# Gated attention block: the first projections between the transposes of x, and a later wait for the gates

## The edit

TensorE's first projection of q goes behind the transposes of blocks 4, 5 and 6 in thirds, each with its own waits (before: in halves behind blocks 7 and 8). The gate projection ab 0 goes behind blocks 7 and 8, k behind 9 and 10, ab 1 behind 11 and 12, ab 2 behind 13 and 14 (before: behind block 15). ScalarE copies out ab 0 after block 9 and ab 1 after block 14. GpSimd's wait for the finished gates moves from ahead of all steps to the first product that reads the gates.

```diff
--- before.py
+++ after.py
@@ -419,7 +419,6 @@
             nc.gpsimd.memset(sq_sum[:, :], 0.0).then_inc(cleared, 1)
             split_lo("z", 0)
             pool.wait_ge(const_in, 16)
-            pool.wait_ge(gate_done, 2)
             pool.wait_ge(cleared, 6)
 
             def step(h, g):
@@ -442,6 +441,8 @@
                                             rq_parts[:, blocks, 0, :].bitcast(fp32), ALU.subtract
                                             ).then_inc(rq_done, 1)
                     wait(pool, gates_done, c - 3)
+                    if is_start(h, g - 1):
+                        pool.wait_ge(gate_done, 2)
                     nc.gpsimd.tensor_tensor(
                         gate_k[:, g1, :, :], gate0[:, blocks, bass.ds(h1 * LAGS, LAGS)],
                         rnorm[:, g1 % 2, BC:2 * BC][:, :, None].broadcast_to([P, BC, LAGS]),
@@ -503,9 +504,10 @@
                     n = "qkv"[b // 3]
                     act.wait_ge(raw_in[n], 16)
                     nc.scalar.activation(w_hi[n][:, :, :], raw[n][:, :, :], ACT.Copy).then_inc(whi_done[n], 1)
-                if b == 3 * BC:
+                if b == 2 * BC + 1:
                     ab_out(0)
-            ab_out(1)
+                if b == 3 * BC + 2:
+                    ab_out(1)
             act.wait_ge(small_in, 16 * 5)
             act.wait_ge(cleared, 6)
 
@@ -774,20 +776,34 @@
                     last.then_inc(proj_done[n], 1)
 
             pe.wait_ge(const_in, 16)
+            def first_q(terms):
+                if terms[0] == 0:
+                    pe.wait_ge(hi_done, BC)
+                    pe.wait_ge(whi_done["q"], 1)
+                elif terms[0] == KT:
+                    pe.wait_ge(wlo_done["q"], 1)
+                else:
+                    pe.wait_ge(lo_done, BC)
+                for i in terms:
+                    w, part = ((w_hi, x_hi), (w_lo, x_hi), (w_hi, x_lo))[i // KT]
+                    last = nc.tensor.matmul(bank_qv[:, :], w["q"][:, i % KT, :], part[:, i % KT, cols(0)],
+                                            start=(i == 0), stop=(i == TERMS - 1))
+                if terms[-1] == TERMS - 1:
+                    last.then_inc(proj_done["q"], 1)
+
+            early, late = range(TERMS // 2), range(TERMS // 2, TERMS)
             for b in range(NB):
                 turn_x(b)
-                half = range((b + 1) % 2 * TERMS // 2, ((b + 1) % 2 + 1) * TERMS // 2)
-                at = (b + 1) // 2
-                if at == BC:
-                    pe.wait_ge(lo_done, BC)
-                    project("q", bank_qv, 0, 0, 0, half)
-                elif at == BC + 1:
-                    project_ab(0, half)
-                elif at == BC + 2:
-                    project("k", bank_kz, 0, 0, 0, half)
-                elif at == BC + 3:
-                    project_ab(1, half)
-            project_ab(2)
+                if BC <= b < BC + 3:
+                    first_q(range((b - BC) * KT, (b - BC + 1) * KT))
+                elif b in (BC + 3, BC + 4):
+                    project_ab(0, early if b == BC + 3 else late)
+                elif b in (BC + 5, BC + 6):
+                    project("k", bank_kz, 0, 0, 0, early if b == BC + 5 else late)
+                elif b in (BC + 7, BC + 8):
+                    project_ab(1, early if b == BC + 7 else late)
+                elif b in (BC + 9, BC + 10):
+                    project_ab(2, early if b == BC + 9 else late)
             project_ab(3)
             pe.wait_ge(cleared, 6)
 
```

## The computation

```python
xn = layernorm(x)                                   # x is 1 x 2048 x 512
q, k, v = (silu(xn @ W) for W in (Wq, Wk, Wv))      # 16 heads of 128
z, a, b = xn @ Wz, xn @ Wa, xn @ Wb                 # a, b: one value per head
q, k, v = (causal depthwise conv, 4 taps)(q, k, v)
q, k = rope(q), rope(k);  q, k = q/|q|, k/|k|
for s in range(4):                                  # four lags
    attn = sum_d(q * lag(k, s)) / sqrt(128)
    out += attn * sigmoid(lag(a, s) * b) * lag(v, s)
out = out * rsqrt(mean(out^2) + 1e-6) * norm_w * silu(z)
g = silu(relu(xn @ sign(up).T * up_scale) @ sign(down).T * down_scale * output_scale)
return x + (out @ Wout) * g
```

## The kernel as it stood

| | |
|---|---|
| median of 3 runs | 1412.47 us (1412.08 to 1413.2) |
| the profiled execution | 1413.44 us, span 1411.6 us |
| TensorE (PE) busy | 1377.4 us, 98% |
| VectorE (DVE) busy | 1025.6 us, 73% |
| ScalarE (ACT) busy | 733.3 us, 52% |
| GpSimd (POOL) busy | 417.2 us, 30% |
| TensorE from 100 to 900 us | 800 of 800 us busy, granted clock 1.00 |
| TensorE from 0 to 20 us | 7.78 us busy |

### Its profile

One profiled execution on the slowest core, in us unless ns is written; L12 is line 12 of the kernel. 1 busy time (PEld: TensorE's weight loads), 2 busy tenths in 40 slices (PEclk: granted clock), 3 DMA queues, 4 the chain that ended last, 5 costly groups with the idle time before them and its releaser, 6 DMA issues. The chain is left out here.

```text
span 1411.6 us, 23209 instructions
## 1 busy us (share of the span) xinstructions
PE 1377.4 (98%) x7048; PEld 1164.4 (82%) x7048; DVE 1025.6 (73%) x1597; ACT 733.3 (52%) x2146; POOL 417.2 (30%) x504
## 2 busy tenths in 40 slices
PE   6999999999999999999999999998899999999998
PEld 4778888888888888888888888886788888888886
DVE  7889999999999999999999999995113322234442
ACT  5655655556655556555565655553554444332221
POOL 6142443434434344444444444432000000000001
PEclk9999999999999999999999999999899999999999
DMA  9123333433344333443334333332431101065454
GB/s 303 38 70 88 90 83 97 99 87 89 79 100 102 75 97 74 104 97 78 93 74 111 89 82 89 82 83 72 137 120 53 45 22 45 25 185 171 142 170 157
DMA packets 103962, 137.60 MB, mean 97 GB/s; under 512 B 11248, under 2 KB 48112, under 8 KB 103664
## 3 DMA queue, kind: packets, MB, share of 16 engines
q1 hardware_dynamic: 94704, 120.28, 29.6%
q0 software_dynamic: 9216, 16.78, 7.0%
HBM read 61.53 MB, written 25.17 MB: 61 GB/s over the span
## 5 line engine op out<-in xcount | busy, mean ns | idle before, releaser
L431 POOL TENSOR_TENSOR rnorm<-norms,neg_half 128x8 f32<-128x8 f32 x64 | 126.2, 1971 | 366.4 <-DVE norms L663 366.4
L556 ACT ACTIVATE bank<-bank 128x128 f32<-128x128 f32 x512 | 133.7, 261 | 86.3 <-PE bank L829 86.3
L638 DVE SCALAR_TENSOR_TENSOR y_v<-u_v,cw_v,y_v 128x512 f32<-128x512 f32 x192 | 172.7, 899 | 6.8
L638 DVE SCALAR_TENSOR_TENSOR y_k<-u_k,cw_k,y_k 128x512 f32<-128x512 f32 x192 | 159.7, 832 | 16.5 <-ACT y_k L536 9.5
L1141 DVE TENSOR_TENSOR hid_lo<-relu,hid_hi 128x512 fp32r<-128x512 f32 x64 | 44.3, 693 | 172.3 <-ACT hid_hi L1087 172.3
L638 DVE SCALAR_TENSOR_TENSOR y_q<-u_q,cw_q,y_q 128x512 f32<-128x512 f32 x192 | 144.2, 751 | 30.0 <-ACT y_q L536 22.3
L1059 POOL TENSOR_TENSOR g_buf<-g_buf,up_raw 128x512 f32<-128x512 f32 x3 | 3.8, 1278 | 402.7 <-DVE g_buf L1162 402.7
L1182 DVE TENSOR_TENSOR hid_lo<-o_raw,hid_hi 128x512 fp32r<-128x512 f32 x64 | 44.3, 692 | 101.4 <-ACT hid_hi L1107 101.4
L1083 ACT ACTIVATE relu<-bank,us_sb 128x512 f32<-128x512 f32 x64 | 44.1, 689 | 121.7 <-PE bank L1222 121.7
L1107 ACT ACTIVATE hid_hi<-o_raw 128x512 fp32r<-128x512 f32 x64 | 40.5, 633 | 121.8 <-PE bank L1252 116.8
L1237 PE MATMUL bank<-down_sign,hid_hi 128*128 128x512 f32 x256 | 99.8, 390 | 0.9 <-DVE hid_lo L1141 0.9
(11 more groups left out here) (173 smaller groups left out, 3560.9 us busy)
## 6 DMA issues: line engine op xcount, KB each, us to landing
swapped_q<-y_q SPq DMA_DIRECT2D x128, 128.0 KB, 2.3
swapped_k<-y_k SPq DMA_DIRECT2D x128, 128.0 KB, 2.3
sq_sum<-out_sq POOLq DMA_DIRECT2D x64, 256.0 KB, 3.4
o_scratch<-o_buf SPq DMA_DIRECT2D x64, 256.0 KB, 2.5
o_raw<-o_scratch SPq DMA_DIRECT2D x64, 256.0 KB, 3.2
raw_q<-in_wq SPq DMA_DIRECT2D x16, 256.0 KB, 3.1
raw_k<-in_wk SPq DMA_DIRECT2D x16, 256.0 KB, 3.6
raw_v<-in_wv SPq DMA_DIRECT2D x16, 256.0 KB, 4.5
```

The costliest lines, as they stand in the source:

```text
L431: nc.gpsimd.tensor_tensor(rnorm[:, g1 % 2, :], norms[:, g1 % 2, :], neg_half[:, 0:2 * BC], ALU.pow).then_inc(root_done, 1)
L556: last = nc.scalar.activation(block_of, block_of, ACT.Square, accum_out=norms[:, g1 % 2, i * BC + b:i * BC + b + 1])
L638: nc.vector.scalar_tensor_tensor(y[n][:, g % 2, :], u[n][:, g % 2, i:i + CH], cw[n][:, bass.ds(h * TAPS + i, 1)], y[n][:, g % 2, :], ALU.m ...
```

## On the chip

New time over old: 0.9955, so close to no change.

The changed kernel takes 1406.43 us (median of 6 runs, 1405.46 to 1406.96) against 1412.53 us for the kernel before, timed with it (6 runs). The ratio is 0.9955, with a 95% interval of 0.9943 to 0.9967: 6.1 us faster, between 4.7 and 8.1 us. The profiled execution took 1406.96 us, with a span of 1405.2 us.

The account below looks back on a forecast made before the run. TensorE was taken to bound almost the whole kernel, with gains only where it idles: 1412.5 - 6.0 (gate wait and clock) - 1.7 (order) = 1404.8 us, range 1401.5 to 1408.5.

Parts of the forecast that it names:

- The forecast for this step: Second chunk's parts after GpSimd's moved wait: ready near 72.1 us, before TensorE's 72.8 us, so its 2.96 us wait goes.
- The clock behind the wait: Two 10 us stretches after TensorE's wait, granted clock 0.76 and 0.90: the fall goes, 3.4 us at most, taken as 3.0.
- The gate part: Where the pipeline of heads fills: TensorE's 2.96 us wait and the clock's fall behind it both go, 6.0 us.
- the order: While x's blocks are prepared: q and one gate projection fill TensorE's gaps, 1.7 us counted of roughly 4 on offer.
- The new idle spells: TensorE idle about 1 us after block 13 and about 1.5 us before the last gate projection, awaiting low parts.
- The other way: Two new idle spells drop the clock, some 3.4 us each; fill costs 9 us against 6 gained, 1415.5 us; slower 0.02.

## Looking back

### Why the prediction was right, and where it was off

The prediction said 1404.8 us, 7.7 us faster, as 6.0 us from GpSimd's later wait for the gates and 1.7 us from the new order of TensorE's projections between the transposes of x. Measured were 1406.43 us and 6.1 us.

- **The main cause is GpSimd's wait.** GpSimd held back the first chunk's norms until the gates were finished at about 68.4 us, and then had two chunks (of 512 rows) to work through while TensorE stood idle for 2.96 us ahead of the small product that reads the result. With this wait alone moved to its use, the kernel took 1408.47 us against 1412.86 us, and TensorE reached that product 25.01 us after its second q projection instead of 28.11 us. The forecast for this step (result ready near 72.1 us, TensorE there at 72.8 us) came out at 71.9 and 72.3 us.
- **The clock behind the wait.** The prediction added 3.0 us for the granted clock of 0.76 and 0.90 behind the idle time. That an idle TensorE causes it was shown by filling the wait with 12 useless matmuls, with no wait of GpSimd shortened: the clock stayed at 1.00, the step behind it took 14.45 us instead of 17.41 us, and the kernel 1409.42 us against 1412.86 us (1.6 us came from another place, a shorter transfer near the end of attention, and 0.8 us was lost to a late full rate near 25 us). The Trainium skill, "TensorE: Matmul & The Clock Gate", section "What's actually happening", describes a gate with a half and a full rate that follows how busy the engine was; the trace agrees (2.06 us and about 1.1 us for four matmuls of 512 columns).
- **The gate part came out, the order fell short.** Between the traces of the kernels before and after, the wait gave 3.10 us (forecast 2.96) and the clock behind it 3.06 us (forecast 3.0), together 6.2 us against 6.0, of the 6.4 us between the two spans. The stretch where the order was changed gave 0.67 us, and 0.31 us of that went to a later arrival of x's first blocks. So the term that was mis-sized is the 1.7 us of the order, and it makes up most of the 1.6 us that the total lacks.
- **That the clock term fitted is in part luck.** 3.0 us was the figure of one execution. The same wait cost 3.06 and 3.09 us in the two traces of the kernel before, but only 1.69 us in the kernel with the new order alone, where the full rate came back sooner.
- **The times of the two parts alone are less clear than the traces.** The wait moved alone gave 4.4 us (interval 3.1 to 6.9), and the difference between the kernel with the order alone (1411.44 us) and with both (1406.43 us) is 5.0 us. The trace of the first holds both savings in full, 3.10 and 3.06 us, and a loss of 1.2 us ahead of them: TensorE's full rate came at 26 to 27 us instead of 24 us, with the same TensorE program up to there. The order alone gave 1.4 us (0.1 to 2.7), but of the 2.0 us in its trace 1.37 us are the shorter half rate behind the wait and 0.75 us the order's own stretch.
- **Why the order gives anything.** The prediction counted work moved into gaps (q and a gate projection) less the new idle spells. The traces show another part: the first matmuls of q ran at the half rate in every kernel without useless matmuls ahead of them, wherever q stood, and with the old order the rest of q's projection and in two executions block 8's transposes met it too. With 12 useless matmuls behind the transposes of blocks 4 to 6 and no projection moved, the stretch from block 4 to the second q projection took 32.33 us, against 32.50 us with the new order, 33.17 us in the kernel before and 34.39 us with GpSimd's wait alone moved, where the full rate came late.
- **The new idle spells came as forecast** (0.71 and 1.46 us, forecast 1 and 1.5 us): the low part of x that the third gate projection waits for was ready at 33.98 us, forecast near 33. The prediction named the loss and not where it hurts. This gate projection now stands ahead of block 15's transposes and pushes them back, and behind these stand ScalarE's high part of the block, its 1.28 us table load, q's Silu and the first convolution. With the gate projection put back behind block 15, this convolution started 24.90 us after block 4's transposes instead of 26.55 us. That kernel took 1405.05 us, which is not clear of the 1406.43 us, and x's blocks came 1.2 us sooner in its trace.
- **The other way**, that the new spells bring the half rate as well, did not happen: behind 0.71 and 1.46 us of idle time four matmuls took 1.16 us, the full rate; behind the 2.96 us they still took 2.06 us in the kernel before.
- **Nothing was given back later.** From the next such small product (at 93.19 us before, at 86.67 us after) to the sums that open the feed-forward part it was 900.12 us before and 900.28 us after.

### What to carry to other kernels

An in-order engine should wait for a late operand at the instruction that reads it: one early wait on an engine that is 30% busy cost 3.1 us here, and up to 3.1 us more because TensorE came back at half rate. Price an idle spell of TensorE with the clock behind it, and take that price from several traces, as it was 1.7 us in one and 3.1 us in two others. Where TensorE starts a kernel in short bursts, look at what stands at the point where the bursts end: in one trace of each, useless matmuls ahead of it did as much as moving real work (32.33 and 32.50 us for the stretch, 33.17 us before). Moving work ahead of transposes that everything else waits for can cost what it brings. And when a part alone gives less than forecast, look in its trace where the missing time lies: here 1.2 us of it lay ahead of everything that the edit touched.

### What the runs showed of the hardware

- TensorE's rate near the start is not in the granted-clock column, so 1.00 does not mean the full rate there: the column shows 1.00 from 10 to 30 us in the kernel before, where four matmuls took 2.06 us at 21.60 us and 1.09 us at 25.06 us. Only the durations tell. Behind the wait at 73 us the column did fall.
- The full rate came at about 24 us in both traces of the kernel before and at about 26 to 27 us in two kernels with the same TensorE program up to there. In three kernels with the new order it came at about 21, 20 and 16.5 us. "What's actually happening" in the Trainium skill's "TensorE: Matmul & The Clock Gate" says that this point varies, by half a microsecond either way; it does vary here, but by more, and up to 1.2 us of kernel time hung on it.
- A normalization on VectorE that takes 0.55 us alone took 1.93 us beside GpSimd's memset of 1.80 us, in the kernel before (from 34.28 us) as in the one with the gate projection put back behind block 15 (from 32.43 us), where TensorE waited 1.79 us for it. In both it ended 0.28 us after the memset did. The Trainium skill, "SBUF — State Buffer", section "A bandwidth-pool intuition that's wrong (but worth ruling out)", says that GpSimd and VectorE's operations that use two ports block each other fully; that the end follows the memset's so closely agrees with it.
- The stretch from the small product at 93.19 us in the kernel before (and its like in the others) to the sums that open the feed-forward part was 898.5 us in the two kernels with extra matmuls and 899.8 to 900.4 us in the six others. ScalarE's last wait for the accumulating transfer of sq_sum was 3.84 and 3.85 us in the two and 5.24 to 5.84 us in the six, as the timelines of the kernel before and of the one with matmuls added behind blocks 4 to 6 show:

```profile
985.49 0.60 ACT L579 ACTIVATE out_sq<-bank 128x512 f32<-128x512 f32 x1 [5.58 <-DMA sq_sum<-out_sq]
```

```profile
976.08 0.60 ACT L580 ACTIVATE out_sq<-bank 128x512 f32<-128x512 f32 x1 [3.84 <-DMA sq_sum<-out_sq]
```

Why that transfer was 1.7 us faster was not settled. It is part of what these two kernels gained.
